# Layers 2 and 3 of a graph network on one core: two attention loops laid in slots of four blocks, with three chunk buffers

**Profile.** The page is one execution under the profiler, slowest core; times in us unless marked ns, Lnnn a source line. Parts: engine busy times, 40 slices in busy tenths (PEclk is TensorE's granted clock), DMA queues, the critical chain, the costliest instruction groups (busy, mean ns, idle before and its releaser), DMA issues. The chain is left out here.

```text
span 4451.8 us, 59364 instructions
## 1 busy us (share of the span) xinstructions
PE 2913.6 (65%) x13774; PEld 2171.5 (49%) x13775; DVE 2314.6 (52%) x5369; ACT 1604.8 (36%) x3613; POOL 1809.3 (41%) x1951
## 2 busy tenths in 40 slices
PE   1223249997276999999993477676771467767771
PEld 0213249996134666666662355454550345545551
DVE  5011126665544777777775244444448344444447
ACT  0000014443013555555541344444441344444441
POOL 5777740000103545545540444554540255555540
PEclk6555569999598999999995666666665676666665
DMA  2000000000224555555540222222221222222220
GB/s 86 1 1 2 1 1 2 2 2 1 65 74 121 162 151 155 155 155 162 157 128 16 82 72 74 77 76 74 76 68 29 75 81 79 80 80 79 80 74 29
DMA packets 205585, 320.51 MB, mean 72 GB/s; under 512 B 101460, under 2 KB 143853, under 8 KB 205262
## 3 DMA queue, kind: packets, MB, share of 16 engines
q0 software_dynamic: 91904, 245.16, 20.5%
q1 hardware_dynamic: 113615, 74.60, 6.3%
HBM read 293.71 MB, written 27.81 MB: 72 GB/s over the span
## 5 line engine op out<-in xcount | busy, mean ns | idle before, releaser
L1500 POOL DMA_INDIRECT t_rows<-table_h,t_istage x896 | 854.7, 954 | 768.8 <-PE t_pso L1597 443.2
L1597 PE MATMUL t_pso<-t_rows,t_hot 125*125 125x272 f32 (+1 forms) x1792 | 654.4, 526 | 10.3 <-DVE t_rows L1711 5.3
L1103 POOL DMA_INDIRECT b_rows<-table_kv,b_istage x448 | 481.6, 1075 | 414.6 <-PE b_pso L1240 291.7
L1597 PEld LDWEIGHTS t_pso<-t_rows,t_hot 125*125 125x125 f32 x1792 | 440.1, 258 | 118.1 <-issue 11.6
L372 POOL DMA_INDIRECT rotation_list<-r_pstage,r_istage x400 | 394.0, 985 | 140.2 <-issue 137.9
L511 ACT COPY r_neu<-r_psn 128x384 f32<-128x384 f32 (+2 forms) x448 | 184.3, 419 | 573.1 <-remote 305.1
L1526 ACT ACTIVATE t_away_t<-t_psb,t_minus 125x500 f32<-125x500 f32 x224 | 151.5, 677 | 660.1 <-PE t_psb L1573 347.3
L1642 DVE TENSOR_TENSOR acc<-acc,t_pso 125x272 f32 (+1 forms) x448 | 192.8, 430 | 371.8 <-PE t_pso L1597 176.7
L534 PE MATMUL r_psn<-r_neu 128*128 128x128 f32 x768 | 164.6, 298 | 286.5 <-issue 157.6
L1583 PEld LDWEIGHTS t_pss<-node_scores,t_hot_t 125*125 125x125 f32 x1792 | 312.5, 261 | 67.4 <-issue 62.2
L1583 PE MATMUL t_pss<-node_scores,t_hot_t 125*125 x1792 | 323.8, 312 | 0.6 <-issue 0.5
(11 more groups left out here) (382 smaller groups left out, 5627.1 us busy)
## 6 DMA issues: line engine op xcount, KB each, us to landing
t_rows<-table_h,t_istage POOLq DMA_INDIRECT x896
b_attr<-in_attr_t SPq DMA_DIRECT2D x224, 62.5 KB
b_places<-targets SPq DMA_DIRECT2D x28, 488.3 KB
b_rows<-table_kv,b_istage POOLq DMA_INDIRECT x448
table_h<-d_stage SPq DMA_DIRECT2D x50, 132.8 KB
rotation_list<-r_pstage,r_istage POOLq DMA_INDIRECT x400
rotation_list<-l_pad SPq DMA_DIRECT2D x1, 4806.0 KB, 14.2
t_flag<-flags SPq DMA_DIRECT2D x56, 62.5 KB
```

The lines of the kernel that those rows point to most:

```text
L1103: pool.indirect_dma_start(out=rows[:, h, s, :], out_offset=None, in_=table, in_offset=bass.IndirectOffsetOnAxis(ap=istage[:, h, s:s + 1], ...
L1500: pool.indirect_dma_start(out=rows[:, h, s, :], out_offset=None, in_=table, in_offset=bass.IndirectOffsetOnAxis(ap=istage[:, h, s:s + 1], ...
L1597: mm = pe.matmul(ps_o[b % 2][0:P, at:at + mw], hot[:, h, b * G + u, :], rows[0:P, h, b * G + u, 0:mw], start=u % PAIR == 0, stop=u % PAIR ...
```

**Old kernel.**

| what | value |
|---|---|
| median of three runs | 4487.69 us |
| the profiled execution, time and span | 4453.62 us, 4451.8 us |
| mean granted TensorE clock | 0.753 |
| TensorE busy over the span | 2913.6 us (65%) |
| VectorE | 2314.6 us (52%) |
| ScalarE | 1604.8 us (36%) |
| GpSimd | 1809.3 us (41%) |
| first and last product of layers 2 and 3 (L1597) | 2532.4 and 4364.8 us |

**Computes.**

```python
h = (x @ W.T).reshape(n, 8, 32)                  # 8 heads
a_s = sum(h * att_src, -1); a_d = sum(h * att_dst, -1)
logits = leaky_relu(a_s[src] + a_d[dst] (+ a_edge in layer 3), 0.2)
m = segment_max(logits, dst); e = exp(logits - m[dst])
den = segment_sum(e, dst)
out = segment_sum(e / (den[dst] + 1e-16) * h[src], dst)
```

**Change tried.** The two loops are rewritten. A slot of chunk c has four blocks. In block b VectorE multiplies the rows of chunk c by their weights first, then adds the sums of the block before to the accumulator, then does one part of the chain of chunk c+1; the scores of chunk c+2 are rated at the slot's end. TensorE does in each block one part of the chain of c+1, then `expand` of chunk c+2, then `total` of chunk c. Rows, places, one-hots, parts and flags lie in three buffers (RING) instead of two. The targets' places come by a broadcast DMA to all partitions instead of a one-row load and a `spread` matmul into PSUM, and the temporaries `away` and `away_t` go. The factor of the rescale is copied to a tile, `held`, and used in the next slot. Two slots without products (-2 and -1) start the loop.

```diff
+    RING = 3
+    LEAD = 2 * B
-        rows = sb("rows", [ROWS, 2, RUN, RW])
-        places = sb("places", [1, 2, RUN, P], BF16)
+        rows = sb("rows", [ROWS, RING, RUN, RW])
+        places = sb("places", [P, RING, RUN * P], BF16)
...
+        def spans(eng, body):
+            body(-2, RING - 2, -1)
+            body(-1, RING - 1, -1)
+            rounds(eng, body)
...
             @block.gpsimd
-                        if after(c, 2):
-                            pool_wait(pool, summed, (c - 2) * B + b + 1)
+                        if not known(c, RING):
+                            pool_wait(pool, summed, (c - RING) * B + b + 1)
...
             @block.sync
-                    sp.dma_start(places[:, h], places_of[:, bass.ds(c * RUN, RUN), :]).then_inc(loaded[h], 16)
+                    sp.dma_start(places[:, r], targets[:, bass.ds(c * (RUN * P), RUN * P)].to_broadcast([P, RUN * P])).then_inc(loaded[r], 16)
...
             @block.scalar
+                    for b in range(B):
+                        ahead, hence = (block_at(c, r, i, b + k) for k in (LEAD + 1, 2))
+                        if b == 2 and chain:
+                            act.wait_ge(fading, c + 2)
+                            act.activation(fade[:, 1], fade[:, 0], ACT.Exp).then_inc(faded, 1)
+                        if ahead:
+                            turn(*ahead)
+                        if b == 3 and chain:
+                            act.wait_ge(gapped, c + 2)
+                            act.activation(weight, gap[:, 0], ACT.Exp).then_inc(weighed, 1)
...
+                        if hence:
+                            spot(*hence)
...
             @block.tensor
-                    pe.wait_ge(scored, c + 1)
-                    pe.transpose(peak_t, peak[:].rearrange("p s h -> p (s h)"), ident[0:P, 0:P]).then_inc(turned, 1)
-                    pe.wait_ge(scanned, c + 1)
...
                     for b in range(B):
-                        if not final:
-                            if b < B - 1:
-                                spread(c + 1, 1 - h, b + 1)
-                            expand(c + 1, 1 - h, b, word)
-                        total(c, h, b)
+                        if chain and b == 0:
+                            pe.wait_ge(scored, c + 2)
+                            pe.transpose(peak_t, peak[:].rearrange("p s h -> p (s h)"), ident[0:P, 0:P]).then_inc(turned, 1)
+                        if chain and b == 1:
+                            pe.wait_ge(scanned, c + 2)
+                            pe.transpose(ends_row[:, 0:128], head[:, P - 1:P], ident[:])
+                            pe.transpose(ends_row[:, 128:256], tail[:, 0:1], ident[:]).then_inc(rowed, 1)
+                        if chain and b == 2:
+                            pe.wait_ge(begun, c + 2)
...
+                        if chain and b == 3:
+                            pe.wait_ge(hotset, (c + 1) * B + 1)
+                            pe.wait_ge(peaked, c + 2)
+                            pe.matmul(factor, hot[0:1, (r + 1) % RING, 0, :], fade[:, 2], start=True, stop=True)
+                            pe.transpose(most_e, most[:], ident[:]).then_inc(returned, 1)
+                        if fresh:
+                            expand(*later(c, r, i, 2), b, word)
+                        if not known(c, 0):
+                            total(c, r, i, b)
...
             @block.vector
+                    for b in range(B):
+                        last = block_at(c, r, i, b - 1)
+                        if not known(c, 0):
...
+                            message(c, r, i, b)
+                        if chain and b == 3:
+                            dve.wait_ge(returned, e + 1)
...
+                            dve.tensor_copy(held[:], factor).then_inc(holding, 1)
+                        if last:
+                            add(*last, past if b == 0 else now)
...
+                        if chain and b == 0:
+                            dve.wait_ge(turned, e + 1)
...
+                        if chain and b == 1:
...
+                        if chain and b == 2:
+                            dve.wait_ge(colled, e + 1)
...
+                    if not ends_at(c, CHUNKS - 2):
+                        assert rate(*later(c, r, i, 2)) == (3 if own else 2)
```

More of the change, by code:

```diff
@@ L1405, in _, with attend_phase @@
                 add(CHUNKS - 1, (CHUNKS - 1) % 2, B - 1, word)
-def attend_phase(nc, con, g, layer, acc, ntab, table, places_of, borders, edge_parts=None):
+def attend_phase(nc, con, g, layer, acc, ntab, table, targets, borders, edge_parts=None):
     own = layer == 2
@@ L1440, in attend_phase @@
         begins = sb("begins", [1, 2, RUN, H])
[L1441 to L1447, removed]
+        lane, flag = sb("lane", [1, RING, 2, H * LANE], BF16), sb("flag", [128, RING, 2, P], BF16)
+        fade, held = sb("fade", [1, 3, H]), sb("held", [P, H])
@@ L1448, in attend_phase @@
+        ps_s, ps_t, ps_m = psum("pss", 512), psum("pst", 512), psum("psm", 512)
+        ps_o = [psum(f"pso{k}", 512 * GP) for k in range(2)]
         expanded = ps_s[0:P, 0:RUN * nw].rearrange("p (s d) -> p s d", d=nw)
[L1449 to L1450 removed]
         peak_t = ps_t[:, 0:P]
+        most_e = ps_t[0:P, 0:128]
         ends_row = ps_t[0:1, 128:384]
[L1453 to L1454 removed]
@@ L1462, in attend_phase @@
[L1462 to L1475, removed]
@@ L1477, in after @@
-        def after(c, n):
-            return not isinstance(c, int) or c >= n
+        starts = ps_t[:, 384:386]
+        factor = ps_t[0:P, 392:392 + H]
+        weight = ps_m[0:P, 0:RUN * H].rearrange("p (s h) -> p s h", h=H)
+        staged, setup, broad, hot_ts, expandset, distant, hotset = (
+            sem(n) for n in ("staged", "setup", "broad", "hot_t", "expanded", "distant", "hot"))
+        scored, turned, scanned, rowed, carried, colled, peaked, returned, fading, faded, factored, gapped, weighed, looped = (
+            sem(n) for n in ("scored", "turned", "scanned", "rowed", "carried", "colled", "peaked", "returned", "fading", "faded",
+                             "factored", "gapped", "weighed", "looped"))
@@ new lines, in attend_phase, with rounds @@
+        mset, summed, added, dv, rescaled, begun, holding = (sem(n) for n in ("mset", "summed", "added", "dve", "rescaled", "begun", "holding"))
+        gathered = [sem(f"gathered{k}") for k in range(RING * B)]
+        loaded, laned, partset = ([sem(f"{n}{k}") for k in range(RING)] for n in ("loaded", "laned", "partset"))
+        def rounds(eng, body):
+            for r in range(RING):
+                body(r, r, 0)
+            with eng.Fori(1, CHUNKS // RING - 1) as i:
+                for r in range(RING):
+                    body(i * RING + r, r, i)
+            for c in range(CHUNKS - RING - 1, CHUNKS):
+                body(c, c % RING, c // RING)
@@ new lines, in spans, with known, ends_at, later @@
+        def spans(eng, body):
+            body(-2, RING - 2, -1)
+            body(-1, RING - 1, -1)
+            rounds(eng, body)
+        def known(c, n):
+            return isinstance(c, int) and c < n
+        def ends_at(c, n):
+            return isinstance(c, int) and c >= n
+        def later(c, r, i, k):
+            return c + k, (r + k) % RING, i + (r + k) // RING
+        def block_at(c, r, i, k):
+            e = later(c, r, i, k // B)
+            return None if known(e[0], 0) or ends_at(e[0], CHUNKS) else (*e, k % B)
@@ L1483, in _, with stage @@
             def _(pool):
-                def stage(c, h):
-                    pool.tensor_copy(istage[:, h], g["srcs"][:, bass.ds(c * RUN, RUN)]).then_inc(staged, 1)
-                def body(c, h):
+                def stage(c, r, i):
+                    if not known(c, RING):
+                        for k in range(B):
+                            pool.wait_ge(gathered[r * B + k], i * (16 * G))
+                        pool.nop(nofuse=True)
+                    pool.tensor_copy(istage[:, r], g["srcs"][:, bass.ds(c * RUN, RUN)]).then_inc(staged, 1)
@@ L1488, in body @@
+                def body(c, r, i):
                     pool_wait(pool, staged, c + 1)
                     for b in range(B):
-                        if after(c, 2):
-                            pool_wait(pool, summed, (c - 2) * B + b + 1)
[L1492 to L1497, removed]
+                        if not known(c, RING):
+                            pool_wait(pool, summed, (c - RING) * B + b + 1)
+                        if b == B - 1 and not ends_at(c, CHUNKS - 1):
+                            stage(*later(c, r, i, 1))
@@ L1498, in body @@
                         for u in range(G):
                             s = b * G + u
[L1500 to L1503, removed]
+                            pool.indirect_dma_start(out=rows[:, r, s, :], out_offset=None, in_=table,
+                                                    in_offset=bass.IndirectOffsetOnAxis(ap=istage[:, r, s:s + 1], axis=0)).then_inc(gathered[r * B + b], 16)
@@ L1537, in hots, with spot @@
```

(136 more changed lines are left out.)

156 lines of the change are left out of this document (40 added, 116 removed).

**Estimate beforehand.** GpSimd's gathers set a floor of 20.7 us a chunk unless the clock stays low; about 23 us was expected. 28 x 23 plus 50 is 695 us a layer against 890, so 4487.7 - 390 gives 4095 us, 8 in 10 between 3960 and 4240.

**Effect.** New time over old: 0.9385, so faster.

The changed kernel took 4198.15 us, the median of ten runs (4184.92 to 4213.88), against 4470.32 us for ten runs of the kernel before. The ratio is 0.9385, 95% interval 0.9364 to 0.9406: 6.15% faster, 272 us between the medians. The profiled execution has a span of 4186.2 us, against 4451.8 us.

A forecast was written before the change was run, and what follows sets the result against it.

The forecast's parts named there:

- the interleaving: Layers 2 and 3: the chain of chunk c+1 lies between the four blocks of chunk c, instead of a serial relay.
- gathers run further ahead: Layers 2 and 3: gathers run up to three chunks ahead; before, waiting for two buffers, GpSimd stood idle 158.8 of 600 us.
- 195 us saved a layer: Layers 2 and 3: about 695 us a layer against 890, so 195 us saved in each and 390 in both.
- The layer before: Layers 2 and 3 before the change: 28 chunks of 31.1 us and the start, some 890 us a layer.
- A chunk after: Layers 2 and 3 after the change: about 23 us a chunk, with TensorE busy near 75% and a mixture of clocks.
- Filling and draining: Ends of each layer's loop: two slots without products and two without gathers, some 50 us a layer.
- the floor of GpSimd's gathers: Each chunk of layers 2 and 3: 16 gathers of 0.95 us, 0.30 between, with the index copy 20.7 us.
- a mixture of clocks on TensorE: TensorE in layers 2 and 3: 15 to 16 us a chunk at full clock, 26 at half; a mixture, about 23 us.
- The strongest way to the other side: Layers 2 and 3: half clock, 1 us waiting per block, 30 us a chunk, 4510 us; slower by over 1%: chance 0.02.

**Why the prediction was right in direction and short in size.**

**The main cause of the gain is the interleaving, as forecast.** The chain of small steps (scores, transposes, scans, carry, last scan) of chunk c+1 now runs between the four blocks of chunk c. With the chain put back in front of the blocks and everything else left as changed, the kernel took 4568.5 us, ratio 1.016 to the kernel before instead of 0.9385, and a chunk 30.1 us instead of 24.0. Buffers, broadcast places and the removed spread matmuls give nothing without it. That run left the chain's last transpose in the fourth block, and of its 6.1 us a chunk 2.4 are a longer wait of VectorE just behind this transpose, which had ended some 4 us before: part of what the interleaving saves is time in which a finished step is seen late, of which more below.

**It needs the third buffer and the order on TensorE.** Scores are rated two chunks ahead of the products. With gathers held back to the lead of two buffers the kernel took 4625.5 us (ratio 1.029), 32.0 us a chunk, waiting for the rows in every slot. With the products of a block ahead of the scores of the later chunk it took 4334.8 us (0.965), 26.3 us a chunk. So "gathers run further ahead" was rightly on the list, but as a condition and not as a gain of its own.

**The sum was 195 us saved a layer, the traces have 145 and 128.** From its first gather to its last product layer 2 was 881 us (2480.0 to 3360.8) and is 736 (2485.7 to 3221.3); layer 3 was 860 us (3504.8 to 4364.8) and is 732 (3366.6 to 4098.9). That makes 273 us for the two, and the medians differ by 272. Three terms were off. The layer before was taken at 890 us, from one chunk of 31.1 us where the mean chunk took 30.5 and 29.7: 9 and 30 us too many. A chunk after was taken at 23 us where it takes 24.2 and 24.0, some 30 us a layer. Filling and draining were taken at 50 us where they take about 60. The forecast of 4095 us was 103 us too low, and 4198 us lies inside 3960 to 4240 because that range was wide, not because the sum was close.

**The step that failed is what was thought to hold a chunk above the floor of GpSimd's gathers, 20.7 us.** The prediction laid it to a mixture of clocks on TensorE. The granted clock was indeed low, 0.70 in layer 3. But with extra matmuls that nothing reads, which raised it from 0.69 to 0.78 in layer 3 and from 0.72 to 0.84 in layer 2, the kernel got 0.8% slower (they also cost time of their own). Nor does VectorE's work pace a slot: three quarters of its multiplication left out changed the ratio from 0.9385 to 0.9354. Half of TensorE's products left out changed it to 0.9327; there the clock fell to 0.50 and TensorE stayed nearly as busy, so that run alone doesn't clear TensorE. The run with plain loads below says more: with TensorE's work untouched a slot fell to 17.5 us and the clock rose to 0.85 by itself, so the low clock looks like a follower of the waiting and not its cause.

**What holds a slot is that the ends of TensorE's steps are seen late while GpSimd issues gathers back to back.** The chain crosses from TensorE to VectorE four times a slot, in the order of both programs, and the sums of each block cross as well; a delay counts where VectorE has already come to the wait. In 500 us of layer 3 VectorE waited 114.5 us in the two places where the trace names a releaser that had long been done, an estimated 5.5 us a slot. In the changed kernel a transpose that ended at 3730.28 us let VectorE go on at 3732.48, and a product that ended at 3722.93 at 3726.13. Of the 82 hand-overs of the chain between 3500 and 4000 us VectorE stood idle over 0.5 us too long in 22, in 16 of them at the last transpose; in the kernel before it was 7 of 94. With plain loads of the same size in place of the gathers, and no instruction of the other engines changed, the kernel took 3799.8 us (ratio 0.849), 17.5 us a chunk. With only every second gather replaced it took 3794.1 us (0.850), 17.3 us a chunk: half of the gathers gone took all of the delay away. In these two kernels none of 91 and none of 88 such hand-overs was late.

The same can be counted over all recorded signals of TensorE in layer 3, from the modelled end of the matmul that raises a semaphore to the semaphore's recorded update, matched in order, against the gathers that began in the 5 us before. For 83 of 399 signals before and 33 of 244 after no update is recorded; they are left out.

| gathers begun in the last 5 us | before, 3550 to 4250 us: late by over 0.5 us | after, 3500 to 4000 us |
|---|---|---|
| 0 or 1 | 0 of 75 | none such |
| 2 | 0 of 67 | 0 of 30 |
| 3 | 22% of 96 | 41% of 66 |
| 4 | 68% of 78 | 90% of 115 |

With plain loads alone none of 270 such signals was late. With every second gather replaced none of 220 was, and 60 of them had three gathers begun in the last 5 us: with a plain load between the gathers even this count delays nothing, which points at gathers back to back rather than at their number.

In the kernel after, 85% of the late signals came over 0.4 us after the end of the last gather (median 1.6 us), though GpSimd is in such a pause only 16% of the time: a late signal mostly comes through when GpSimd stands in a wait itself. A reading that fits, and that no run here tests: GpSimd soon stands three chunks ahead, waits for products, and that pause lets the signals through; slots that are faster make the gathers denser and so more signals late, and shorter work changes almost nothing. GpSimd's waits are themselves for TensorE's signals, so the trace alone doesn't tell whether the pause releases the signals or both end by something else.

Three things limit the account. The plain loads also take less of GpSimd's time (0.54 us against 0.95 and a pause of 0.30), so the fall from 24.0 to 17.5 us is not all to be had with 16 gathers, whose floor stays 20.7 us; that GpSimd paced the changed kernel itself is unlikely, as it had 87 us of waits for products in 500 us and the rating of scores almost never waited for rows. The plain loads also read fixed neighbouring rows and not scattered ones, and no run kept the gathers and only spaced them out. And where in the chip a signal is held wasn't shown, only when.

**The strongest way to the other side did not come.** It had TensorE at half clock in every slot, with a microsecond of waiting in each block. The clock stayed a mixture: in windows of 1 us of the changed kernel it was 1.00 from 3700 to 3706 us, 0.50 from 3707 to 3709, and 1.00 again from 3710 to 3713.

**What to carry to other kernels.**

A serial chain of small steps before heavy blocks is best cut into as many parts as there are blocks and laid between the blocks of the chunk before; it needs a buffer more for what is fetched, and the work that the next chain step reads must stand ahead of the bulk. Look at the rest by taking work away: if neither engine's work moves the time, look at the hand-overs between them, from the end of one step to the start of its reader. On this chip, where gathers from GpSimd stand back to back beside a relay of engines, replacing every second one by another kind of load can be worth more than what was taken off VectorE or TensorE (here 9.4%, 0.850 against 0.9385, in a trial that doesn't load the right rows, against 0.3% and 0.6%). Spacing the gathers out may do the same; it wasn't run.

**What the runs showed of the hardware that was not expected.**

- The end of a TensorE step, and with it whatever waits for it on VectorE, ScalarE and GpSimd, is seen over 0.5 us late in 62% of the recorded signals of layer 3 after the change (median of these 2.4 us, four in five of them 0.9 to 4.2 us), in 23% before it, and in none with plain loads. In the blend phase of the kernel after (1600 to 2400 us), where gathers are sparser, it is 10%, and between layers 2 and 3 (3225 to 3360 us), where there are none, 0 of 50.
- Late signals can come together: of three steps of TensorE that ended at 3709.93, 3710.07 and 3710.85 us the updates are recorded at 3714.08, 3714.11 and 3714.21, and ScalarE goes on at 3714.24, VectorE and GpSimd at 3714.45. The last gather before had ended at 3712.33.
- The Trainium skill, "SBUF — State Buffer", section "Who interferes with whom", says that DMA doesn't contend with a compute engine and knows of one interference with GpSimd, over the SBUF ports that it shares with VectorE. For the length of instructions the runs agree: VectorE's multiplication took 1236 ns in the mean beside gathers and 1237 beside plain loads, and the gathers took 940 to 1134 ns each. The delay here is in the hand-over and not in an instruction.
- Taking work off TensorE can lower the granted clock and hide the saving: with half the products gone it stood at 0.50 where it had been 0.70, each matmul 681 ns instead of 561. The Trainium skill, "TensorE: Matmul & The Clock Gate", Part 1, has the clock throttled by default and released by activity; the traces agree, 1.00 in the blend phase with TensorE busy 19.38 of 20 us, and 0.50 with half of the products, TensorE busy 363 of 500 us.
